# The router of a GNN and expert block: its weights as the stationary operand, z as the moving one

## The diff under test

The router's weights become a stationary operand of 128 columns (`rw_wide`, the 8 high and 8 low columns repeated eight times), and z moves over it: two products of 512 columns, one for `zT_lo` and one for `zT_hi`, give the logits with experts on the partitions. Four ScalarE copies (`logit_copy`) take, for token block t, the 32 partitions from 32t on and the block's 128 columns into `lgT`. One f32 product of `lgT` with a constant of ones and zeros (`pairs`, 32 columns) puts them on token rows and adds the parts (`logit_transpose`). VectorE then needs one copy from PSUM where it needed a copy and an addition. The product by `zT_lo` now goes over the low columns of the weights too. Besides, the order of the steps changes on all engines, at the start, in the loop and at the end; for TensorE the loop is shown.

```diff
-        rwT_parts = sb("rwT_parts", [P, 2 * E], F32R)
+        rw_wide = sb("rw_wide", [P, P], F32R)
+        lgT = sb("lgT", [P, P])
+        pairs = sb("pairs", [P, T * E])
...
+            blocks = ident[:].rearrange("p (t q e) -> p t q e", t=T, e=E)
+            const(nc.gpsimd.tensor_tensor(pairs[:].rearrange("p (t e) -> p t e", t=T), blocks[:, :, 0], blocks[:, :, 1],
+                                          ALU.add))
...
+            def logit_copy(n):
+                if absent(n):
+                    return
+                act.wait_ge(lgT_ps, n.count(1, 1))
+                rows = P // T
+                for t in range(T):
+                    own = slice(t * rows, (t + 1) * rows)
+                    last = nc.scalar.activation(lgT[own, :], bankB[own, t * P:(t + 1) * P], ACT.Copy)
+                last.then_inc(lgT_ready, 1)
...
-                parts = bankB[:, 0:T * 2 * E].rearrange("p (t r e) -> p t r e", t=T, r=2)
-                nc.vector.tensor_copy(lg[:, :, 0:E], parts[:, :, 1, :]).then_inc(lg_copied, 1)
-                dve.wait_ge(lg_copied, n.count(1, 1))
-                nc.vector.tensor_tensor(lg[:, :, 0:E], lg[:, :, 0:E], parts[:, :, 0, :], ALU.add).then_inc(lg_ready, 1)
+                nc.vector.tensor_copy(lg[:, :, 0:E],
+                                      bankB[:, 0:T * E].rearrange("p (t e) -> p t e", t=T)).then_inc(lg_ready, 1)
...
-            split(rwT_parts[:, 0:E], rwT_parts[:, E:2 * E], rwT[:])
+            copies = rw_wide[:].rearrange("p (u r e) -> p u r e", r=2, e=E)
+            split(copies[:, :, 0], copies[:, :, 1], rwT[:].unsqueeze(1).to_broadcast([P, P // (2 * E), E]))
...
-                for t in range(T):
-                    cols = slice(t * P, (t + 1) * P)
-                    at = t * 2 * E
-                    mm(bankB[:, at:at + 2 * E], zT_hi[:, n.parity, cols], rwT_parts[:], True, False)
-                    last = mm(bankB[:, at:at + E], zT_lo[:, n.parity, cols], rwT_parts[:, 0:E], False, True)
-                last.then_inc(lg_ps, 1)
+                mm(bankB[:], rw_wide[:], zT_lo[:, n.parity], True, False)
+                mm(bankB[:], rw_wide[:], zT_hi[:, n.parity], False, True).then_inc(lgT_ps, 1)
+
+            def logit_transpose(n):
+                if absent(n):
+                    return
+                pe.wait_ge(lgT_ready, n.count(1, 1))
...
+                mm(bankB[:, 0:T * E], lgT[:], pairs[:], True, True).then_inc(lg_ps, 1)
...
             def iteration(i):
                 a, b, n, f = i.at(-2), i.at(-1), i.at(1), i.at(2)
                 router(i)
                 aggregate(n)
+                logit_transpose(i)
+                up(i, 0)
+                down(b, 0)
                 output_transposes(a)
-                down(b, 0)
-                up(i, 0)
                 up(i, 1)
                 ffn1(n, 0)
                 ffn1(n, 1)
                 up(i, 2)
-                down(b, 1)
+                up(i, 3)
+                adj_transposes(f, 0)
                 weight_transpose(i)
                 ffn2(n)
-                adj_transposes(f, 0)
-                up(i, 3)
                 up(i, 4)
+                down(b, 1)
+                up(i, 5)
                 down(b, 2)
-                bias(b)
-                adj_transposes(f, 1)
-                up(i, 5)
                 down(b, 3)
                 up(i, 6)
                 down(b, 4)
+                up(i, 7)
+                bias(b)
                 down(b, 5)
                 z_transposes(n)
-                up(i, 7)
+                adj_transposes(f, 1)
                 down(b, 6)
                 down(b, 7)
```

More of the change, by code:

```diff
@@ L224, in gnn_moe_block @@
         zlo_ready = sem("zlo_ready")
+        lgT_ps = sem("lgT_ps")
+        lgT_ready = sem("lgT_ready")
         lg_ps = sem("lg_ps")
-        lg_copied = sem("lg_copied")
         lg_ready = sem("lg_ready")
@@ L413, in _ @@
             read_rows(group[13], 3)
-            store(group[12], rows(group[12], out_rows))
             write_row(group[14])
@@ L419, in _ @@
             read_rows(group[14], 2)
+            read_rows(group[14], 3)
             write_lines(group[14])
-            read_rows(group[14], 3)
+            store(group[12], rows(group[12], out_rows))
             write_row(group[15])
             read_rows(group[15], 0)
+            write_lines(group[15])
             read_rows(group[15], 1)
-            store(group[13], rows(group[13], out_rows))
-            write_lines(group[15])
             read_rows(group[15], 2)
             read_rows(group[15], 3)
+            store(group[13], rows(group[13], out_rows))
             store(group[14], rows(group[14], out_rows))
@@ L541, in _ @@
             assert const.n == CONSTS
+            pool.wait_ge(b2_landed, 16)
+            add_bias(group[0])
+            ln2_rstd(group[0])
             add_bias(group[1])
-            ln2_rstd(group[0])
             residual(group[0])
             add_self(nc.gpsimd, pool, group[2])
+            ln2_rstd(group[1])
+            ln1_rstd(group[2])
             add_self(nc.gpsimd, pool, group[3])
             add_bias(group[2])
-            ln2_rstd(group[1])
-            ln1_rstd(group[2])
             gap_first(group[1])
@@ L694, in _ @@
             normalise(group[1])
-            aT_copy(group[1])
             act.wait_ge(w2_landed, 16)
             nc.scalar.activation(w2_hi[:], w2_sb[:], ACT.Copy).then_inc(w_high, 1)
+            aT_copy(group[1])
             hidden_relu(group[1], 0)
@@ L700, in _ @@
             z_high(group[0])
+            logit_copy(group[0])
             gelu(group[0], 0)
@@ L703, in _ @@
             gap_tanh(group[0])
+            adjT_copy(group[2], 0)
             gelu(group[0], 2)
+            adjT_copy(group[2], 1)
             gelu(group[0], 3)
-            adjT_copy(group[2], 0)
+            z_high(group[1])
             c_whole_copy(group[0])
-            adjT_copy(group[2], 1)
+            normalise(group[2])
             gelu(group[0], 4)
-            z_high(group[1])
+            logit_copy(group[1])
+            aT_copy(group[2])
             gelu(group[0], 5)
-            normalise(group[2])
+            cT_copy(group[0])
+            hidden_relu(group[2], 0)
+            gap_tanh(group[1])
             gelu(group[0], 6)
-            aT_copy(group[2])
+            high(group[0], 0)
             gelu(group[0], 7)
-            high(group[0], 0)
-            cT_copy(group[0])
-            gap_tanh(group[1])
+            hidden_relu(group[2], 1)
+            gelu(group[1], 0)
             high(group[0], 1)
-            gelu(group[1], 0)
             gelu(group[1], 1)
             high(group[0], 2)
-            hidden_relu(group[2], 0)
-            hidden_relu(group[2], 1)
+            c_whole_copy(group[1])
             high(group[0], 3)
+            high(group[0], 4)
             gelu(group[1], 2)
-            c_whole_copy(group[1])
-            high(group[0], 4)
             gelu(group[1], 3)
+            normalise(group[3])
+            gelu(group[1], 4)
             high(group[0], 5)
-            gelu(group[1], 4)
-            normalise(group[3])
+            high(group[0], 6)
             gelu(group[1], 5)
-            high(group[0], 6)
             high(group[0], 7)
@@ L739, in iteration @@
                 a, b, n, f = i.at(-2), i.at(-1), i.at(1), i.at(2)
+                gelu(b, 6)
                 adjT_copy(n, 0)
                 z_high(i)
+                adjT_copy(n, 1)
                 high(b, 0)
-                adjT_copy(n, 1)
+                gelu(b, 7)
+                logit_copy(i)
                 yT_copy(a)
-                gelu(b, 6)
+                aT_copy(n)
                 high(b, 1)
+                gelu(i, 0)
                 high(b, 2)
-                gelu(b, 7)
@@ L762, in iteration @@
                 high(b, 5)
+                gelu(i, 5)
+                normalise(f)
                 high(b, 6)
-                normalise(f)
-                gelu(i, 5)
                 high(b, 7)
+                cT_copy(i)
             run(act, iteration)
+            gelu(group[13], 6)
+            gelu(group[13], 7)
+            z_high(group[14])
             adjT_copy(group[15], 0)
-            z_high(group[14])
+            adjT_copy(group[15], 1)
             high(group[13], 0)
-            adjT_copy(group[15], 1)
+            logit_copy(group[14])
@@ L773, in _ @@
             high(group[13], 1)
-            gelu(group[13], 6)
+            aT_copy(group[15])
             yT_copy(group[12])
-            gelu(group[13], 7)
-            aT_copy(group[15])
             high(group[13], 2)
+            gelu(group[14], 0)
+            hidden_relu(group[15], 0)
             gap_tanh(group[14])
-            gelu(group[14], 0)
+            hidden_relu(group[15], 1)
+            high(group[13], 3)
+            high(group[13], 4)
             gelu(group[14], 1)
-            high(group[13], 3)
@@ L783, in _ @@
-            hidden_relu(group[15], 0)
-            hidden_relu(group[15], 1)
```

(161 more changed lines are left out.)

28 lines of the change are left out of this document (12 added, 16 removed).

## The program it belongs to

```python
# x (32, 256, 128), adj (32, 256, 256); W1 (128, 256), W2 (256, 128); 8 experts of (128, 128) each
x = x + gnn(layernorm(x), adj)          # relu(((1 + eps) * x + adj @ x) @ W1 + b1) @ W2 + b2
z = layernorm(x)
logits = z @ router_w.T                 # router_w (8, 128)
probs = softmax(logits)
rw, re = top_k(probs, 2)
rw = rw / rw.sum(-1)
for e in range(8):
    h = gelu(z @ w1[e] + b1[e])
    y = h @ w2[e] + b2[e]
    out = out + combine[:, e:e+1] * y   # combine holds rw at re, 0 elsewhere; out begins as z
x = x + out
```

## Baseline

| | before |
|---|---|
| median of three runs, us | 332.04 (331.15 to 332.3) |
| profiled execution: its time, us | 332.29 |
| profiled execution: span, us | 330.4 |
| granted TensorE clock, mean | 0.994 |
| busy: TensorE (products) | 320.2 us, 97% |
| busy: TensorE (weight loads) | 264.5 us, 80% |
| busy: VectorE | 289.2 us, 88% |
| busy: ScalarE | 242.2 us, 73% |
| busy: GpSimd | 179.1 us, 54% |

### Its profile

One profiled execution on the slowest core, in us unless ns is written; L12 is line 12 of the kernel. 1 busy time (PEld: TensorE's weight loads), 2 busy tenths in 40 slices (PEclk: granted clock), 3 DMA queues, 4 the chain that ended last, 5 costly groups with the idle time before them and its releaser, 6 DMA issues. The chain is left out here.

```text
span 330.4 us, 6801 instructions
## 1 busy us (share of the span) xinstructions
PE 320.2 (97%) x1719; PEld 264.5 (80%) x1719; DVE 289.2 (88%) x963; ACT 242.2 (73%) x471; POOL 179.1 (54%) x273
## 2 busy tenths in 40 slices
PE   5999999999999999999999999999999999999995
PEld 2668787888888888888888888888888888878685
DVE  2668889999989999998989999898999989979982
ACT  1465788877787878778786888778688777868640
POOL 4639093755829284573919476392837649062200
PEclk9799999999999999999999999999999999999999
DMA  5921519183463817455371836537191744217092
GB/s 160 283 64 46 240 34 327 56 277 112 157 205 88 290 48 240 147 194 175 124 253 37 282 102 194 195 109 248 52 320 52 249 141 165 94 37 262 6 303 54
DMA packets 39946, 53.04 MB, mean 161 GB/s; under 512 B 2506, under 2 KB 31732, under 8 KB 39924
## 3 DMA queue, kind: packets, MB, share of 16 engines
q1 hardware_dynamic: 39696, 52.77, 49.2%
q10 hardware_dynamic: 228, 0.02, 0.1%
HBM read 47.54 MB, written 4.46 MB: 157 GB/s over the span
## 5 line engine op out<-in xcount | busy, mean ns | idle before, releaser
L653 ACT ACTIVATE g_sb<-bankH,mb1T 128x512 f32<-128x512 f32 x128 | 86.4, 687 | 27.4 <-PE bankH L1187 27.0
L987 DVE TENSOR_TENSOR gc<-g_sb,c_bc 128x512 f32<-128x512 f32 x128 | 86.7, 699 | 2.1 <-issue 1.8
L995 DVE TENSOR_TENSOR gc_lo<-gc,gc_hi 128x512 fp32r<-128x512 f32 x120 | 81.5, 698 | 1.9 <-ACT gc_hi L663 1.9
L663 ACT ACTIVATE gc_hi<-gc 128x512 fp32r<-128x512 f32 x120 | 72.9, 631 | 3.1 <-DVE gc L987 1.6
L1187 PE MATMUL bankH<-zT_hi,w_lo 128*128 128x512 f32 x128 | 54.8, 428 | 0.2
L492 POOL TENSOR_TENSOR gap<-top 128x4 f32<-128x4 f32 x14 | 2.9, 210 | 91.3 <-DVE top L930 91.3
L1187 PE MATMUL bankH<-zT_lo,w_hi 128*128 128x512 f32 x128 | 50.5, 395 | 0.0
L1187 PE MATMUL bankH<-zT_hi,w_hi 128*128 128x512 f32 x128 | 50.5, 394 | 0.0
L1187 PE MATMUL bankY<-gc_hi,w_lo 128*128 128x512 f32 x120 | 49.3, 411 | 0.0
L1187 PE MATMUL bankY<-gc_lo,w_hi 128*128 128x512 f32 x120 | 47.4, 395 | 0.0
L1187 PE MATMUL bankY<-gc_hi,w_hi 128*128 128x512 f32 x120 | 47.2, 393 | 0.0
(11 more groups left out here) (147 smaller groups left out, 643.9 us busy)
## 6 DMA issues: line engine op xcount, KB each, us to landing
c_bc<-c_row SPq DMA_DIRECT2D x64, 512.0 KB, 5.7
adj_sb<-in_adj SPq DMA_DIRECT2D x16, 512.0 KB, 7.6
x_sb<-in_x SPq DMA_DIRECT2D x16, 256.0 KB, 6.6
out<-o_sb SPq DMA_DIRECT2D x16, 256.0 KB, 2.3
w_sb<-in_L_ffn_w SPq DMA_DIRECT2D x2, 512.0 KB, 5.8
c_lines<-cT SPq DMA_DIRECT2D x16, 48.0 KB
W_sb<-in_L_gnn_W SPq DMA_DIRECT2D x2, 128.0 KB, 5.5
c_row<-c_whole SPq DMA_DIRECT2D x16, 16.0 KB, 1.4
```

The source lines that it names most:

```text
L653: nc.scalar.activation(g_sb[:, e, :], bankH[e % 2][:], ACT.Gelu, bias=mb1T[:, e:e + 1]).then_inc(g_ready, 1)
L663: nc.scalar.activation(gc_hi[:, e % DEPTH, :], gc[:, e % DEPTH, :], ACT.Copy).then_inc(hi_ready, 1)
L987: nc.vector.tensor_tensor(gc[:, e % DEPTH, :], g_sb[:, e, :], c_bc[:, i.parity, e, :], ALU.mult).then_inc(gc_ready, 1)
L995: nc.vector.tensor_tensor(gc_lo[:, e % DEPTH, :], gc[:, e % DEPTH, :], gc_hi[:, e % DEPTH, :].bitcast(F32), ALU.subtract).then_inc(lo_read ...
```

## A guess before measuring

The prediction took TensorE to bound the kernel where the change acts: 0.69 us added for 0.81 removed, 0.12 less per group, 1.9 over 16 groups, so 332.04 less 1.9 is 330.1 us, range 327.0 to 333.0.

## Measured

New time over old: 1.0144, so slower.

| | before | after |
|---|---|---|
| median, us | 332.17 (4 runs, 331.15 to 333.4) | 336.62 (4 runs, 334.9 to 338.74) |
| ratio to before, 95% interval | | 1.0144 (1.0108 to 1.0181) |
| profiled execution: its time and span, us | 332.29, 330.4 | 338.74, 336.6 |
| start to the first router product, us | 26.84 | 30.92 |
| first to third router, us | 29.33 | 30.16 |

The kernel is 4.45 us slower by the medians. The five stretches add up to the spans. The profiled execution of after took 2.1 us more than its median, so they tell where time went, and the medians how much.

The account below looks back on a forecast made before the run.

Parts of the forecast that it names:

- The saving on TensorE: Router in each group: 0.81 us of old products removed, 0.69 added, 0.12 us less per group, 1.9 us over 16 groups.
- as long as no new wait opens: TensorE between two routers: the condition under which the change is worth what it adds to or takes from the products.
- the four copies fit under the aggregation: ScalarE in each group: four copies, 1.1 us, run under the aggregation of almost 2 us, with 3.8 us free.
- The new order was taken for neutral in the loop: Loop groups: the forecast sum of 0.12 us less per group held no term for the new order.
- The start and the end were put at nothing: Start and end of the kernel: new orders left at nothing, with a swing of a microsecond each way allowed.
- The way to a slower kernel that the prediction named: Before each group's router: VectorE's low part of z late by 0.26 us, net loss 0.14, time 334.3 us; slower 0.18.

## Review

### Why the prediction was wrong

The main cause of the 4.45 us, and the one that a run shows: the changed kernel's new order lets the routing chain wait for a load. With nothing but that load put back ahead of the last broadcast read of the combine weights, the kernel took 333.53 us instead of 336.62, so 3.1 us come from there, and the twelve loop groups took 226.26 us instead of 229.18. About 1.6 us remain (333.53 against 331.90 of the kernel before beside it; 1.0042, 1.0009 to 1.0074). They are what is left of two larger amounts: with the load put back the loop saves 2.6 us on the kernel before (228.85), so the start and the end cost 4.2, an estimate from 1.6 and 2.6. The load thus undid the saving, and the start and the end made the kernel slower; of these no run separated more than one step.

- **The saving on TensorE was forecast and is real.** The prediction took the old router's 0.81 us, two wide products of 0.47 us together and an f32 product of 0.22, and gave 0.12 us per group. The two wide products took 0.47, the f32 product with 32 columns 0.14, and a group without a wait takes 18.85 us instead of 19.06: 0.21. The Trainium skill, "TensorE: Matmul & The Clock Gate", section "LDWEIGHTS (loading the stationary operand)", gives a weight load a time by its columns and not by its rows, by its formula an estimate of 107 ns for 128 columns. The old router's eight products, each with a stationary operand of 128 columns and only 8 or 16 moving ones, took 0.10 us each, which is near it, while the f32 product's two passes, 0.07 each, lie below it.
- **The step that failed was "as long as no new wait opens".** The prediction took the change to be worth what it takes from TensorE's products, and of new waits it asked only whether the four copies fit under the aggregation and whether z's low part comes late. The copies fit (1.11 us under 1.72). It did not follow the logits onward. They now pass through copies, the end of the aggregation and one more product, and are in place 2.71 to 2.85 us behind the router's start, where they had been at 1.57 to 1.65 in most groups. From there a chain over VectorE, GpSimd and ScalarE leads to the transpose of the expert weights, which TensorE wants about 8 us behind the router. Before, that chain ended 6.7 to 7.5 us behind it in most groups, with 0.4 to 1.2 us to spare. With only the router changed and the old order of all steps kept, TensorE waited in every loop group and the kernel took 352.84 us, 5.95% more than before (part of it by one GpSimd step of the chain that took 2.65 us instead of 0.25 in three groups). The bare saving would have made it faster.
- **The new order was taken for neutral in the loop.** It makes the chain late by itself: VectorE finds the best logits only 3.99 to 4.17 us behind the router, for 1.97 to 2.41 in most groups before, since it now splits the aggregation's result first; with the old router in the new order it found them at 4.42 to 4.59. No run moved that step alone. Yet on the whole it suits the late logits: it brings 352.84 down to 336.62. One of its steps lets GpSimd add to the adjacency diagonal before it gives the gap of the two best logits. That takes 1.4 us out of the chain where the load has landed in time, and with this step alone undone the kernel took 343.7 us. But the addition needs the adjacency load, which the new order issues behind one more 512 KB broadcast. Where the addition began by 3.27 us behind the router, the group took 18.84 to 18.92 us, and where it began at 3.48 to 4.35, it took 19.07 to 19.73. So six of twelve groups gave back all that the router had saved, and more.
- **The start and the end were put at nothing.** This is the second step that failed, and by the estimate of 4.2 us, clock included, the larger one. In the profiled execution the first router came 4.1 us later. About 1.4 us of that is a longer wait for z (1.60 us for 0.20); with the low part of the experts' weights put back ahead of the first residual it was still 1.15 us, and the kernel took 335.64 us, not told apart from 336.62. About 1.3 us more is the clock: behind that wait the granted clock was 0.59, and four transposes took 0.91 us instead of 0.58, sixteen passes 2.79 instead of 1.78. The Trainium skill, "TensorE: Matmul & The Clock Gate", Part 1, names 1.2 GHz as the level of an idle array; the trace agrees on the level (granted 0.50 from 27.0 to 30.4 us). And 1.1 us was lost by the transposes behind the first aggregation already (14.94 for 13.87 us), where a pair of opening products took 1.87 us for 0.96. Not all of this is the order's. The kernel in which only the gap's place in the loop was undone has the same start; in its execution those transposes began at 13.87 us too, the wait for z was 1.59, the clock behind it 1.00, and the third router came at 57.99 us, against 61.08 in the changed kernel and 56.17 before. By that execution the order costs 1.8 us up to the third router. The other 3.1 belong to the profiled execution, 2.5 of them to products ahead of the first router that ran at about half speed. How often the kernel before and the changed one fall into either case, no run shows. In the last group, where nothing hides the chain, the logits are in place 3.0 us behind the router instead of 2.0, and the transpose of the weights comes 7.82 us behind it instead of 6.84: 1.0 of the end's 1.6 us.
- **The way to a slower kernel that the prediction named did not occur.** It feared that the low part of z would come late for the router. In the loop the router follows the product ahead of it by 0.23 us, without a wait.
- **The new order costs by itself too.** With the old router in it the kernel took 339.61 us, 1.0181 of before (1.014 to 1.0222). The router saves 3.0 us there by the medians, but the interval overlaps that of the changed kernel (1.0108 to 1.0181). Each alone was slower than both together, and both together were slower than neither.

### What to carry to other kernels

When a change saves on the busiest engine, follow its result to where that engine next needs it, and compare the added latency with the idle time that this chain had left (here 1.2 us against 0.4 to 1.2). An engine that takes its steps in order and waits for a load holds back all that stands behind it, so a load's place among other transfers can set the time of a chain that has nothing to do with it. An order of steps at the start and the end is paid once, but here it cost, by the estimate, more than the loop could save in twelve groups (4.2 us against 2.6), so it needs a figure of its own in the sum. A saving on TensorE and an order that suits it should be timed apart and together.

### What the runs showed of the hardware that was not expected

An f32 product of 32 columns stands 0.14 us from the next one, 0.07 a pass, while fp32r products of 8 or 16 columns stand 0.10 apart. The granted clock behind an idle TensorE at the start is not the same in every execution: with a wait of 1.6 us it fell to 0.55 to 0.6 in three profiled kernels of this order (first router at 30.9 to 31.2 us) and stayed at 1.00 in a fourth (28.4 us). The fourth had shown its low clock earlier, 0.62 between 9 and 13 us, as the kernel before did (0.57); a fifth, with a wait of 1.15 us, showed it later, 0.61 between 36.7 and 41.0 us. This may be a part of the spread of single runs, such as 332.18 to 336.66 us with the load put back; no run shows how large a part.
